# An audio tower on one core: weight tiles' low parts first, two GpSimd operations held back, the steps' preparation divided in three, weight chunks one turn later

**Profiler page.** How to read it: one execution, slowest core, us unless ns; L and a number is a source line. 1 busy time by engine, 2 the same in 40 slices (tenths; PEclk the granted TensorE clock), 3 DMA queues, 4 the chain that set the end, 5 groups by cost and what they waited for, 6 DMA issues and landing times.

```text
span 1683.6 us, 30862 instructions
## 1 busy us (share of the span) xinstructions
PE 1657.2 (98%) x7927; PEld 1368.6 (81%) x7927; DVE 1295.7 (77%) x3014; ACT 835.2 (50%) x1462; POOL 993.0 (59%) x1127
## 2 busy tenths in 40 slices
PE   6999999999999999999999999999999999999998
PEld 4888888888878888888888888888888888888887
DVE  8888888888757787777777777777778777777766
ACT  2111111111126566666666566666666666666664
POOL 5666666665515655565565655566565556556565
PEclk9999999999999999999999999999999999999999
DMA  3000000000014646555655555565565655566563
GB/s 99 30 29 28 29 29 29 29 19 9 16 42 108 133 117 137 137 122 121 136 129 125 131 123 121 131 141 120 118 138 118 134 137 123 119 137 129 118 139 82
DMA packets 183230, 164.70 MB, mean 98 GB/s; under 512 B 90564, under 2 KB 118972, under 8 KB 183200
## 3 DMA queue, kind: packets, MB, share of 16 engines
q1 hardware_dynamic: 182144, 164.22, 42.6%
q10 hardware_dynamic: 1056, 0.13, 0.0%
HBM read 149.82 MB, written 14.45 MB: 98 GB/s over the span
## 4 chain that ended last, share of the span: by engine, by line
PE 90%; DMA 3%; DVE 2%; POOL 2%; issue 2%; SPq 1%; ACT 0%; POOLq 0%; DVEq 0%
PE u_ps L1107 7%; PE u_ps L1109 7%; PE u_ps L1108 7%; PE x_ps L1253 7%; PE y_ps L1295 6%; PE x_ps L1263 6%; PE x_ps L1254 6%; PE x_ps L1259 6%; PE x_ps L1267 6%; PE y_ps L1292 6%; PE x_ps L1260 6%; PE y_ps L1293 6%; PE u_ps L1129 3%; DMA cbb<-routing_weights 3%; PE ta_ps L1116 2%; PE pa L1193 2%
## 5 line engine op out<-in xcount | busy, mean ns | idle before, releaser
L570 POOL TENSOR_TENSOR scaled<-sig,cbb 128x512 f32<-128x512 f32 (+1 forms) x511 | 649.6, 1275 | 471.3 <-ACT sig L718 388.6
L1032 DVE TENSOR_TENSOR x_ps<-x_ps,scaled 128x512 f32<-128x512 f32 (+1 forms) x511 | 351.2, 687 | 242.4 <-POOL scaled L570 238.9
L724 ACT ACTIVATE hid_hi<-x_ps 128x512 fp32r<-128x512 f32 (+1 forms) x544 | 322.5, 593 | 231.2 <-DVE x_ps L1032 214.4
L718 ACT ACTIVATE sig<-x_ps 128x512 f32<-128x512 f32 (+1 forms) x544 | 321.4, 591 | 172.3 <-PE x_ps L1263 116.4
L1038 DVE TENSOR_TENSOR hid_lo<-x_ps,hid_hi 128x512 fp32r<-128x512 f32 (+1 forms) x544 | 365.3, 672 | 25.9 <-ACT hid_hi L724 25.3
L1253 PE MATMUL x_ps<-x_hi,w_hi 128*128 128x512 f32 (+1 forms) x544 | 224.7, 413 | 0.3 <-ACT sig L718 0.3
L623 ACT ACTIVATE at_hi<-ta_ps 128x512 fp32r<-128x512 f32 x63 | 37.8, 600 | 374.1 <-PE t_ps L1118 374.1
L1259 PE MATMUL x_ps<-x_hi,w_hi 128*128 128x512 f32 (+1 forms) x544 | 210.6, 387 | 0.9 <-DVE hid_lo L1038 0.8
L1295 PE MATMUL y_ps<-hid_lo,w_hi 128*128 128x512 f32 (+1 forms) x544 | 210.3, 387 | 0.2 <-DVE hid_lo L1038 0.2
L1263 PE MATMUL x_ps<-x_lo,w_hi 128*128 128x512 f32 (+1 forms) x544 | 210.3, 387 | 0.0
L1254 PE MATMUL x_ps<-x_hi,w_lo 128*128 128x512 f32 (+1 forms) x544 | 210.3, 386 | 0.0
(11 more groups left out here) (154 smaller groups left out, 2409.9 us busy)
## 6 DMA issues: line engine op xcount, KB each, us to landing
cbb<-routing_weights SPq DMA_DIRECT2D x240, 512.0 KB, 6.2
chunk<-ffw SPq DMA_DIRECT2D x16, 408.0 KB, 3.1
cbb<-routing_weights SPq DMA_DIRECT2D x14, 384.0 KB, 5.0
h_tokens<-h_sb SPq DMA_DIRECT2D x63, 64.0 KB, 1.5
h_attended<-h SPq DMA_DIRECT2D x32, 126.0 KB
h2c<-h_attended SPq DMA_DIRECT2D x60, 64.0 KB, 2.2
h_tok<-h_tokens SPq DMA_DIRECT2D x30, 126.0 KB
out<-y_sb SPq DMA_DIRECT2D x58, 64.0 KB, 3.7
```

The source lines that it names most:

```text
L570: nc.gpsimd.tensor_tensor(scaled[:, j, 0:w], sig[:, j, 0:w], cbb[:, k % 2, (q - 2) % BATCH, 0:w], ALU.mult).then_inc(s_sc, 1)
L718: nc.scalar.activation(sig[:, SIG_SLOT[q], 0:width(g)], x1_ps[:, q % 2, 0:width(g)], ACT.Silu).then_inc(s_silu, 1)
L724: nc.scalar.activation(hid_hi[:, k, 0:width(g)], x3_ps[:, X3_SLOT[q], 0:width(g)], ACT.Copy).then_inc(s_hi, 1)
L1032: nc.vector.tensor_tensor(hid, hid, factor, ALU.mult).then_inc(s_h, 1)
```

**Timings so far.**

| what | us |
|---|---|
| device time, median of 3 runs | 1686.34 (1685.06 to 1687.94) |
| device time of the profiled execution | 1685.44 |
| its span | 1683.6 |
| TensorE busy, whole span | 1657.2 (98%) |
| TensorE idle ahead of weight tile 2's products (to 18.95) | 3.70 |
| TensorE idle ahead of the transposes of step 2 (to 29.26) | 1.66 |
| TensorE busy from 30 to 50 | 20.00 of 20.00 |
| VectorE: preparation of 2 steps, 4.67 to 5.70 in the chain of waits | 1.03 |
| VectorE: preparation of 61 steps, 21.89 to 25.86 in the chain of waits | 3.97 |
| VectorE: low parts of tile Y, 13.58 to 17.75 (two operations) | 1.98 and 2.17 |
| VectorE: low parts of tiles 2 and 3, with GpSimd idle | 1.17 each |
| GpSimd: the two held operations at step 1, 12.34 to 16.68 | 2.13 and 2.13 |
| GpSimd: the same two at step 2 | 1.07 and 1.27 |
| VectorE idle ahead of the factor of step 3, for GpSimd's slot | 0.60 |
| first load of a weight chunk issued at | 25.88 |

**Task.**

```python
# 1: signature; B = 128, 63 steps, C = 8 channels (time and 7 inputs)
x = concatenate([t, inp], -1); dx = transpose(x[:, 1:] - x[:, :-1], (1, 0, 2))
def step(levels, v):                       # levels of 8, 64, 512, 4096
    e = [v]
    for k in range(1, 4):
        e.append(outer(e[-1], v) / (k + 1))
    new = [levels[k] + e[k] + sum(outer(levels[i], e[k - 1 - i]) for i in range(k)) for k in range(4)]
    return new, concatenate(new, -1)
h = transpose(scan(step, zeros, dx)) @ W.T + b          # (128, 63, 128)
# 2: attention, per sequence, 128 wide
n = layernorm(h)
h = h + softmax((n @ Wq.T) @ (n @ Wk.T).T, axis=1) @ (n @ Wv.T)
# 3: 64 experts of 64, the best 6 of each token, and a shared one of 256
n = layernorm(h)
comb = scatter(softmax(top6(n @ w_gate.T)))
h = h + sum_e comb[e] * ((silu(n @ w1[e].T) * (n @ w3[e].T)) @ w2[e]) + (silu(n @ w_sg.T) * (n @ w_su.T)) @ w_sd.T
```

**Change tried.**

`N_PRE` goes from 20 to 40: `prepare` now runs for steps 2 to 5 behind `factor(1, 1)`, for 6 to 33 behind the body of step 0, and for 34 to 62 behind that of step 1. VectorE splits weight tiles 0 and 1 ahead of `low_parts(0, 0)` instead of tile 0 alone. GpSimd waits, at step 1, for the low parts of all tiles before its last two operations (`b3` and the sum into `s3r`). The first chunk of expert weights is loaded once all preparation is done, and its split on ScalarE and GpSimd follows step 5 instead of step 2; each later chunk is one turn of three steps later too.

```diff
--- before.py
+++ after.py
@@ -79,6 +79,8 @@
 K_V, K_VH, K_VT, K_E1, K_D1 = (C1 + k * C for k in range(5))
 PK = C1 + 5 * C
 FIRST = 2
+SECOND = 2 * RING
+THIRD = 34
 HALF = 3
 X, Y = KT, KT + 1
 ORDER = (0, 1, Y, 2, 3, X)
@@ -358,12 +360,15 @@
                 sp.dma_start(h_dram[:, t, :], h_sb[:, j, :]).then_inc(s_hst[j], 16)
 
             load_chunk(0)
-            with sp.Fori(0, CHUNKS - 1) as i:
+            for j in range(RING):
+                store_h(0, j, j, False)
+            with sp.Fori(0, CHUNKS - 1) as n:
+                i = n + 1
                 for j in range(RING):
                     store_h(i, j, i * RING + j, False)
-                load_chunk(i + 1)
-            with sp.Fori(0, T // RING - CHUNKS) as n:
-                i = n + CHUNKS - 1
+                load_chunk(i)
+            with sp.Fori(0, T // RING - CHUNKS - 1) as n:
+                i = n + CHUNKS
                 for j in range(RING):
                     store_h(i, j, i * RING + j, False)
 
@@ -491,7 +496,7 @@
                 nx = (j + 1) % RING
                 s = slot[:, j, :]
                 if isinstance(t, int) and t in (0, FIRST):
-                    pool.wait_ge(s_pre, N_PRE // 2 if t < FIRST else N_PRE)
+                    pool.wait_ge(s_pre, N_PRE // 4 if t < FIRST else N_PRE // 2)
                 after(pool, s_acc, (t - RING + 1) * C if not isinstance(t, int) or t >= RING else 0)
                 nc.gpsimd.tensor_copy(s[:, O_V:SLOT], steps[:, t, K_V:PK]).then_inc(s_slot, 1)
                 nc.gpsimd.tensor_copy(
@@ -510,6 +515,8 @@
 
                 pool.wait_ge(s_a, t - 1) if not isinstance(t, int) or t > 1 else None
                 nc.gpsimd.tensor_tensor(s2r[:, nx, :], s2r[:, j, :], small[:, 1, :], ALU.add).then_inc(s_s2, 1)
+                if isinstance(t, int) and t == 1:
+                    pool.wait_ge(s_rawlo, N_LO[3])
                 pool.wait_ge(s_b, t + 1)
                 outer(b3[:], s[:, 0:BC], s[:, O_V:O_V + C], C * C).then_inc(s_pool, 1)
                 pool.wait_ge(s_pool, 3 * t + 3)
@@ -524,15 +531,17 @@
 
             for t in range(2):
                 state(0, t, t, False)
-            state(0, 2, 2, False)
+            for t in range(2, SECOND):
+                state(t // RING, t % RING, t, False)
             split_chunk(0)
+            pool.wait_ge(s_pre, N_PRE)
             with pool.Fori(0, CHUNKS - 1) as n:
-                i = n + 1
+                i = n + 2
                 for j in range(RING):
                     state(i, j, i * RING + j, False)
-                split_chunk(i)
-            with pool.Fori(0, T // RING - CHUNKS) as n:
-                i = n + CHUNKS
+                split_chunk(n + 1)
+            with pool.Fori(0, T // RING - CHUNKS - 1) as n:
+                i = n + CHUNKS + 1
                 for j in range(RING):
                     state(i, j, i * RING + j, False)
 
@@ -634,17 +643,17 @@
             high_parts(0, 0)
             for k in ORDER[2:]:
                 split_tile(k)
-            for t in range(1, 3):
+            for t in range(1, SECOND):
                 high_parts(t % RING, t)
             act.wait_ge(s_rawlo, N_LO[3])
             split_chunk(0)
             with act.Fori(0, CHUNKS - 1) as n:
-                i = n + 1
+                i = n + 2
                 for j in range(RING):
                     high_parts(j, i * RING + j)
-                split_chunk(i)
-            with act.Fori(0, T // RING - CHUNKS) as n:
-                i = n + CHUNKS
+                split_chunk(n + 1)
+            with act.Fori(0, T // RING - CHUNKS - 1) as n:
+                i = n + CHUNKS + 1
                 for j in range(RING):
                     high_parts(j, i * RING + j)
 
@@ -867,13 +876,13 @@
                         slot[:, j, O_V + l:O_V + l + 1], prev, ALU.mult, ALU.add).then_inc(s_acc, 1)
 
             factor(0, 0)
-            split_tile(0)
+            for k in ORDER[:2]:
+                split_tile(k)
             low_parts(0, 0)
-            for k in ORDER[1:-1]:
+            for k in ORDER[2:-1]:
                 split_tile(k)
             factor(1, 1)
-            prepare(FIRST, T)
-            assert pre[0] == N_PRE
+            prepare(FIRST, SECOND)
             dve.wait_ge(s_move, 16)
             dve.wait_ge(s_bias, 16)
 
@@ -884,7 +893,12 @@
                     factor((j + 2) % RING, t + 2)
                 tokens(i, j, t, u)
 
-            for j in range(RING):
+            body(0, 0, 0, False, 0)
+            prepare(SECOND, THIRD)
+            body(0, 1, 1, False, 1 % U_RING)
+            prepare(THIRD, T)
+            assert pre[0] == N_PRE
+            for j in range(2, RING):
                 body(0, j, j, False, j % U_RING)
             with dve.Fori(0, (T - RING - BODY) // BODY) as n:
                 for k in range(BODY):
@@ -1354,7 +1368,7 @@
 SIG_SLOTS = 3
 SIG_SLOT = [0, 1, 0, 1] + [q % SIG_SLOTS for q in range(NQ - 4)]
 HI_LAG, LO_LAG = 1, 1
-N_PRE = 20
+N_PRE = 40
 
 SPIN = {"pe_xnT": 17, "pe_pT": 2, "pe_score": 2, "pe_v": 7, "pe_out": 6, "pe_x2T": 16, "pe_gate": 2, "pe_combT": 7}
 N_LOAD = 4
```

**After the run.** The edit hardly moved the run time (+0.3%).

The change made the kernel slower: 1691.45 us (1689.82 to 1692.46) against 1686.34 before, a ratio of 1.003 with a 95% interval of 1.0021 to 1.0039. The range forecast was 1683.0 to 1687.4.

The account below looks back on a forecast made before the run. VectorE was taken to bound the opening and TensorE the rest from 29.26 us on; 4.0 us won by step 2, some 3.2 given back, 0.8 left: 1685.5 us, range 1683.0 to 1687.4.

Parts of the forecast that it names:

- Where the kernel is bound, and that only the opening can change: TensorE sets the pace from 29.26 us on, 7.1 us a step; VectorE does ahead of that, so only there gains.
- What is won by step 2: In the opening, shorter low parts and preparation bring VectorE's factor of step 2 near 25.3 us, not 29.2: 4.0 won.
- How the loss works: The later preparation parts lie between VectorE's factors, so TensorE waits for VectorE in two successive steps.
- How much is lost: Later parts take 2.3 and 2.4 us; TensorE waits 1.6 and about 1.7 us, giving back some 3.2 of 4.0.
- The other side: Later parts' short dependent operations run against GpSimd, 3.5 us each, giving back more than won: 1688.0 us; slower 0.04.
- the taking of turns: At step 1, tile Y's two low parts slowed beside GpSimd's two operations; holding those back saves VectorE 2 us.

**Why the prediction was wrong.**

The main cause of the 5.1 us: two blocks of preparation, for steps 6 to 33 and 34 to 62, were put into VectorE's work between the factors of steps 2, 3 and 4, where VectorE had under 1 us to spare in a step of 7.1 us. Each block took 4.8 to 4.9 us, and each made TensorE wait, so that two steps took 11.2 and 11.3 us. With the preparation put back in one block and all else of the change left, the kernel took 1686.01 us, level with the kernel before (1687.0 beside it), against 1691.45 with the change (1686.34 beside it).

- **Where the kernel is bound, and that only the opening can change: right.** Counted from TensorE's first transposes, the change is 5.28 us late at step 5, and the device time is 5.1 us longer.
- **What is won by step 2: nearly right in size, and one wait was missed.** The forecast had VectorE's factor of step 2 near 25.3 us instead of 29.2. It came at 25.8, 3.4 us earlier by the clock of the trace and 3.1 counted from TensorE's first transposes. The low parts of weight tile Y fell from 1.98 and 2.17 us to 1.34 and 1.22, 1.6 us less where 2 were forecast. Behind the short block the forecast had VectorE wait only for TensorE's transposes. What ends last there is GpSimd: set going by the short block, it makes its outer product of step 2 up to 24.00 us, and the first operation of VectorE's factor, begun at 23.31, takes 0.78 us instead of 0.23 and ends 0.09 us behind it. In the traces of the change and of four variants of it that leave this part as it is, VectorE's wait ahead of the low parts and this operation are 0.71 and 0.78, 0.34 and 1.16, 0.36 and 1.14, 1.25 and 0.25, 0.84 and 0.66 us, about 1.5 together each time. So all five win the same by step 2, whether the transposes come sooner or later.
- **How the loss works: right.** The forecast said that the later blocks lie between the factors and make TensorE wait twice. They do: it waits 3.97 and 2.47 us, each time for VectorE's factor.
- **How much is lost: this step failed.** It said "the later parts take 2.3 and 2.4 us", and TensorE would wait 1.6 and 1.7 us longer. The blocks took 4.84 and 4.89 us, and the two steps lost 4.10 and 4.22. The rest of that sum holds: VectorE's other work of a step, 6.34 us, and a block of 4.84 or 4.89 give 11.18 and 11.23, and the steps took 11.20 and 11.26. The 2.3 and 2.4 were read from the old block (3.97 us for 61 steps), which had run with GpSimd idle: GpSimd was waiting 9.23 us for that very block. Divided, the block no longer held GpSimd back, and the two ran side by side. With GpSimd's two large operations held back during the blocks, these took 2.88 and 2.91 us. So contention with these two was 2.0 us of each block. Another half microsecond remains between 2.88 and the 2.3 of the forecast. Most of it stands in the rows: beside GpSimd's smaller operations one operation of the block took 0.53 us where its like took 0.28, and another 0.51 where its like took 0.38, 0.4 us together. No run took these away, so this part is read from the trace and not shown by an experiment.
- **The other side was named, too small and too unlikely.** The forecast's way to a slower kernel was just this, blocks running against GpSimd at 3.5 us each, at 1688.0 us (1687.8 by its own sum). The same prediction used the taking of turns to explain a gain (tile Y's low parts), and gave it 4% as a loss. The sum with 4.8 us in place of 2.3 gives 2.5 more for each step, so 0.8 won becomes 4.2 lost, 1690.5 us; with 3.1 us won by step 2 instead of 4.0 it is 1691.4, against 1691.45 measured. (The forecast's two losses, 1.6 and 1.7, add up to 3.3, and it took 3.2 for them; that changes nothing.)
- **TensorE's clock was not in the sum, and in this kernel it cost nothing.** Behind the wait of 3.97 us the granted clock was 0.50 of full speed for 3 us, yet with the clock kept up there by extra products, whose result is not used, steps 3 and 4 took 11.2 and 11.3 us all the same, since VectorE set both. It counts as soon as the waits shrink: with GpSimd's two large operations held until VectorE's factor is made, the kernel took 1687.64 us with a fall of the clock behind the wait ahead of step 4, and 1686.22 us with extra products that prevented it.

Ahead of the experiments sizes were missed as well: the change with one block was expected 2.3 us faster than before and was level, and the change with GpSimd held during the blocks was expected at 1686.8 us and took 1690.07. In both, part of the gain was given back by a fall of the clock (1.5 and 1.6 us). What stays open is 1 to 2 us: the device times of the six variants of the change lie 1.1 to 1.8 us lower, against before, than the sums from their traces say. Such a sum rests on one execution of each kernel, and the executions of one kernel are 2 us apart and more (1685.4 to 1687.4 us with the preparation in one block, 1688.5 to 1692.0 with GpSimd held during the blocks). Part of it lies behind the steps: from the end of that stage to the end of the span the trace of the kernel before has 1214.5 us, those of the six variants 1213.4 to 1214.3. No row shows the cause of the rest.

**What to carry to other kernels.**

A duration read from a trace holds for the neighbours that it had there: before work is moved or divided, look at what the other engines did meanwhile, and above all whether one was waiting for this very block, since dividing it sets that engine free to run against it. Deferring work helps only if the place it goes to has room; here VectorE had under 1 us in a step and was given 4.8 us twice, and dividing by steps does not help much: a block for 2 steps alone takes 1.03 us, as each is made of the same ten operations, and that is more than the 0.76 us that VectorE has left in a step (7.10 less 6.34; an estimate from the rows). Single operations of a block, spread over many steps, might fit (not tried). And time won for TensorE ahead of a wait that stays is not only worth nothing: here, with the clock kept up by extra products, the next wait grew from 2.47 to 4.02 us, the clock fell behind it, and that cost 1.6 us.

**What the runs showed of the hardware.**

- VectorE's operations with two SBUF inputs and GpSimd's of 512 elements take turns: 0.38 us became 1.26, and a factor's first operation of 64 elements went from 0.23 to 1.20 when it stood behind one, ending 0.09 us behind GpSimd's. An operation with a single input in SBUF was slowed as well, from 0.28 to 0.53 us beside a GpSimd operation of 128 elements; the factor's product of 512 elements with one input in PSUM was not (0.70 us with and without). Holding GpSimd back for a moment only moves the collision to whatever comes next; only with GpSimd's large operations held past the factors did the collisions with them vanish from VectorE's work in steps 3 and 4 (0.38 and 0.23 us, steps of 9.24 us).
- The length of a wait alone doesn't tell whether TensorE's clock falls behind it: waits of 2.05 and 2.13 us were followed by the lower level (granted clock 0.78 and 0.54 in the stretch), waits of 1.75, 2.12 and 2.47 us in two other kernels were not. The Trainium skill, in "TensorE: Matmul & The Clock Gate", Part 1, gives 1.2 GHz as the level of an idle engine and 2.4 GHz as that of a busy one; the trace agrees, with a granted clock of 0.50 and products 0.43 us apart against 1.00 and 0.23.
- The fall costs 1.5 to 1.6 us each time that it lies open: 8.60, 8.69, 8.71 and 8.73 us for a step of 7.0 to 7.1 in four kernels.
